# A graph network kernel: column sums of the normalized rows by accumulating copies, and the additions of beta, the attention products and the rounding of routed weights moved to earlier places

**Trace summary.** The page is one execution under the profiler, slowest core; times in us unless marked ns, Lnnn a source line. Parts: engine busy times, 40 slices in busy tenths (PEclk is TensorE's granted clock), DMA queues, the critical chain, the costliest instruction groups (busy, mean ns, idle before and its releaser), DMA issues. The chain is left out here.

```text
span 2762.0 us, 41892 instructions
## 1 busy us (share of the span) xinstructions
PE 2306.8 (84%) x14224; PEld 1641.1 (59%) x14224; DVE 1567.8 (57%) x2963; ACT 1046.1 (38%) x2502; POOL 1435.4 (52%) x1573
## 2 busy tenths in 40 slices
PE   6726999999976999999799997699967440799996
PEld 5714666666753555555445442699954440699996
DVE  7797999999882111111111145455577872477776
ACT  6144555555530001011000002445547541566663
POOL 0066777777605767767376660000051746266666
PEclk9998999999997999999899998899989555899998
DMA  7046888898736666666498960100003321231310
GB/s 237 12 154 244 303 292 315 308 314 296 260 110 228 214 206 202 207 197 195 145 303 294 298 216 9 39 0 0 0 26 87 107 75 55 80 111 55 97 34 3
DMA packets 241309, 436.87 MB, mean 158 GB/s; under 512 B 40982, under 2 KB 202024, under 8 KB 235895
## 3 DMA queue, kind: packets, MB, share of 16 engines
q1 hardware_dynamic: 179448, 241.32, 26.9%
q0 software_dynamic: 54688, 128.21, 14.6%
q10 hardware_dynamic: 7008, 65.21, 6.2%
HBM read 330.07 MB, written 116.37 MB: 162 GB/s over the span
## 5 line engine op out<-in xcount | busy, mean ns | idle before, releaser
L861 POOL DMA_INDIRECT e_row_ring<-table,row_source x620 | 592.6, 956 | 268.4 <-issue 226.1
L1416 POOL DMA_INDIRECT e_row_ring<-table,row_source x360 | 344.3, 957 | 230.9 <-issue 191.1
L965 PE MATMUL ps<-e_counts,x 128*128 128x512 f16 (+1 forms) x1372 | 400.5, 374 | 12.0 <-DMA e_counts<-counts 11.5
L1538 PE MATMUL ps<-e_counts,x 128*128 128x512 f16 (+1 forms) x1568 | 390.8, 374 | 18.6 <-DMA e_counts<-counts 16.8
L805 ACT CAST e_staging<-ps 128x392 f16<-128x392 f32 x640 | 307.8, 487 | 248.4 <-PE ps L956 224.5
L899 DVE TENSOR_TENSOR e_hot_hi<-digits,ps 128x1568 f16<-128x1568 f16 x160 | 284.6, 1779 | 0.0
L956 PEld LDWEIGHTS ps<-e_hot_hi,e_hot_lo 128*128 128x128 f16 x1280 | 178.8, 146 | 139.2 <-ACT e_staging L805 26.0
L965 PE MATMUL ps<-e_counts,agg 128*128 128x512 f16 x980 | 236.1, 382 | 15.3 <-DMA e_counts<-counts 15.3
L956 PE MATMUL ps<-e_hot_hi,e_hot_lo 128*128 128x196 f16 x1280 | 218.5, 257 | 21.3 <-DVE e_hot_hi L899 15.4
L1538 PEld LDWEIGHTS ps<-e_counts,x 128*128 128x128 f16 x1568 | 152.9, 98 | 134.3 <-DMA e_counts<-counts 17.2
L896 DVE TENSOR_TENSOR e_hot_lo<-digits,ps 128x1024 f16<-128x1024 f16 x160 | 194.6, 1216 | 51.8 <-PE ps L956 50.6
(11 more groups left out here) (426 smaller groups left out, 5045.7 us busy)
## 6 DMA issues: line engine op xcount, KB each, us to landing
e_counts<-counts SPq DMA_DIRECT2D x161, 896.0 KB
counts<-e_staging ACTq DMA_DIRECT2D x40, 1568.0 KB
exp_w<-in_ffn_w SPq DMA_DIRECT2D x16, 1024.0 KB
e_row_ring<-table,row_source POOLq DMA_INDIRECT x980
table<-x SPq DMA_DIRECT2D x98, 128.0 KB, 1.9
e_counts<-counts SPq DMA_DIRECT2D x14, 672.0 KB
x<-slots SPq DMA_DIRECT2D x64, 130.0 KB, 5.1
heads_table<-proj_out SPq DMA_DIRECT2D x49, 130.0 KB, 2.6
```

What stands on the lines that cost most here:

```text
L861: nc.gpsimd.indirect_dma_start(out=row_ring[:, x % (row_groups * G), :], out_offset=None, in_=table[:, :], in_offset=bass.IndirectOffsetOn ...
L965: mm = nc.tensor.matmul(block_ps(b, k), own[:, h, half_of(k, half)], ring[:, n % S, 0:tiles_of(b), h % L, :], start=(h == 0 and half == 0) ...
L1416: nc.gpsimd.indirect_dma_start(out=row_ring[:, x % (row_groups * G), :], out_offset=None, in_=table[:, :], in_offset=bass.IndirectOffsetOn ...
L1538: mm = nc.tensor.matmul(block_ps(b, k), m.h[:, h, half_of(k, half)], ring[:, n % S, 0:tiles_of(b), h % L, :], start=(h == 0 and half == 0) ...
```

**Timings so far.**

- time, median of 3: 2762.51 us (2762.14 to 2766.76)
- the profiled execution: 2763.72 us, span 2762.0 us, mean granted TensorE clock 0.922
- busy over the span: PE 2306.8 us (84%), DVE 1567.8 (57%), ACT 1046.1 (38%), POOL 1435.4 (52%)
- normalize and the choice of experts: about 1670 to 1728 us of the span
- fetch and split of the weights: about 1728 to 1746 us
- two_experts: about 1746 to 2032 us
- add_and_project: about 2032 to 2122 us

**Computes.**

```python
x = x + L0_gnn(layernorm(x))                # three graph convolutions, relu between
x = x + L0_ffn(layernorm(x)[None])[0]       # two of 8 experts, for all nodes
x = x + L1_gnn(layernorm(x))                # attention over edges
x = x + L1_ffn(layernorm(x)[None])[0]       # switch, 8 experts

# L0_ffn, with B = 1 (xf: the normalized rows)
logits = mean(xf, axis=0) @ Wr + br
w = softmax(softmax(logits) * scale)        # scale caps the expected loads
top_w, top_i = top_k(w, 2); top_w = softmax(top_w)
h = gelu(xf @ W1[e] + b1[e]); y = h @ W2[e] + b2[e]
out = layer_norm(sum(top_w * y) + xf) * gamma + beta

# L1_gnn: xt = x @ weight, by heads; what is read of each node
alpha_l = (xt.reshape(n, 4, 64) * attn_l).sum(-1)
alpha_r = (xt.reshape(n, 4, 64) * attn_r).sum(-1)
```

**Modification.** In `normalize`, PE no longer multiplies the rows with ones. ACT keeps the turned rows for two tiles and one half of the features at a time, by an Identity activation that also accumulates the sum along the nodes, and DVE reduces these partial sums to the mean as a column, so that `route_all` needs no turning of the mean. The loops of this stage are unrolled and its ring has 8 tiles for 7. In `route_all`, the attention weights, gamma and beta are fetched before the choice; the fetches of the routed weights are issued w1 first, then w2, then the biases, with semaphores of their own; DVE makes the attention products while they are under way, and splits w1 ahead of scaling w2. In `two_experts`, POOL adds beta to each tile of x as soon as DVE has read it. `add_and_project` has none of these steps any more.

```diff
--- before.py
+++ after.py
@@ -45,6 +45,7 @@
 SLOT_WIDTH = 260
 NO_NODE = 8192
 DISPATCH_RING = 14
+NORM_PAIRS = 4
 ROW_BUFFERS = 3
 
 
@@ -621,46 +622,53 @@
 
 def normalize(nc, m, tag):
 
-    R = TILE_RING
+    R = 2 * NORM_PAIRS
+    pairs = ceil_div(m.tiles, 2)
     with Stage(nc) as ctx:
         sem = lambda name: ctx.sem(f"{tag}_{name}")
         ring = ctx.enter_context(nc.sbuf_tensor(f"{tag}_ring", [P, R, D], F32))
-        rows_ready, turned, turned_kept, sums_done = sem("rows"), sem("turned"), sem("turned_kept"), sem("sums")
+        col_sums = ctx.enter_context(nc.sbuf_tensor(f"{tag}_col_sums", [P, DK, pairs], F32))
+        rows_ready, turned, turned_kept, summed = sem("rows"), sem("turned"), sem("turned_kept"), sem("summed")
         block = ctx.enter_context(nc.Block())
 
-        def turned_ps(j):
-            return m.ps[:, j, 0:D].rearrange("p (k n) -> p k n", k=DK)
+        def turned_ps(t):
+            return m.ps[:, t % R, 0:D].rearrange("p (k n) -> p k n", n=P)
+
+        def pair_ps(i, k, n):
+            first = 2 * i % R
+            return m.ps[:, first:first + n, k * P:(k + 1) * P]
 
         @block.vector
         def _(dve):
-            def rows(t, j, again, round_):
-                if again:
-                    dve.wait_ge(turned, t + (1 - R))
-                nc.vector.tensor_scalar(ring[:, j, :], tile_of(m.x, t), m.mean[:, ds(t, 1)], m.scale[:, ds(t, 1)],
+            for t in range(m.tiles):
+                if t >= R:
+                    dve.wait_ge(turned, t + 1 - R)
+                nc.vector.tensor_scalar(ring[:, t % R, :], m.x[:, t, :], m.mean[:, t:t + 1], m.scale[:, t:t + 1],
                                         ALU.subtract, ALU.mult).then_inc(rows_ready, 1)
-            tile_loop(dve, m.tiles, [(0, rows)])
-            dve.wait_ge(turned, m.tiles)
-            nc.vector.tensor_scalar(m.mean_row[0:1, :], m.ps[0:1, R, 0:D], 1.0 / m.nodes, None, ALU.mult)
+            dve.wait_ge(turned_kept, pairs * DK)
+            nc.vector.reduce_sum(m.mean_col[:], col_sums[:], AX.X).then_inc(summed, 1)
+            dve.wait_ge(summed, 1)
+            nc.vector.tensor_scalar(m.mean_col[:], m.mean_col[:], 1.0 / m.nodes, None, ALU.mult)
 
         @block.scalar
         def _(act):
-            def keep(t, j, again, round_):
-                act.wait_ge(turned, t + 1)
-                nc.scalar.copy(m.agg[:, :, ds(t * P, P)], turned_ps(j)).then_inc(turned_kept, 1)
-            tile_loop(act, m.tiles, [(0, keep)])
+            for i in range(pairs):
+                n = min(2, m.tiles - 2 * i)
+                act.wait_ge(turned, 2 * i + n)
+                for k in range(DK):
+                    nc.scalar.activation(m.agg[:, k, 2 * i * P:(2 * i + n) * P].rearrange("p (t n) -> p t n", n=P),
+                                         pair_ps(i, k, n), ACT.Identity,
+                                         accum_out=col_sums[:, k, i:i + 1]).then_inc(turned_kept, 1)
 
         @block.tensor
         def _(pe):
-            def turn(t, j, again, round_):
+            for t in range(m.tiles):
                 pe.wait_ge(rows_ready, t + 1)
-                if again:
-                    pe.wait_ge(turned_kept, t + (1 - R))
-                nc.tensor.matmul(m.ps[0:1, R, 0:D], m.ones[:, 0:1], ring[:, j, :], start=not again and j == 0,
-                                 stop=False, skip_group_check=True)
+                if t >= R:
+                    pe.wait_ge(turned_kept, ((t - R) // 2 + 1) * DK)
                 for k in range(DK):
-                    last = nc.tensor.transpose(turned_ps(j)[:, k, :], ring[:, j, k * P:(k + 1) * P], m.ident[:])
+                    last = nc.tensor.transpose(turned_ps(t)[:, k, :], ring[:, t % R, k * P:(k + 1) * P], m.ident[:])
                 last.then_inc(turned, 1)
-            tile_loop(pe, m.tiles, [(0, turn)])
 
 
...
@@ -1733,7 +1741,7 @@
     with Stage(nc) as ctx:
         sem = lambda name: ctx.sem(f"route_{name}")
         buf = lambda name, shape, dt=F32: ctx.enter_context(nc.sbuf_tensor(f"route_{name}", shape, dt))
-        wr, br, mean_col = buf("wr", [P, DK, E]), buf("br", [1, E]), buf("mean_col", [P, DK])
+        wr, br = buf("wr", [P, DK, E]), buf("br", [1, E])
         row, tmp, prob = buf("row", [1, E]), buf("tmp", [1, E]), buf("prob", [1, E])
         over, ratio, expd = buf("over", [1, E]), buf("ratio", [1, E]), buf("expd", [1, E])
         rev_i, rev = buf("rev_i", [1, E], I32), buf("rev", [1, E])
@@ -1742,8 +1750,12 @@
         choice_f, choice, share = buf("choice_f", [1, 2]), buf("choice", [1, 2], I32), buf("share", [1, 4])
         shares, b2_rows = buf("shares", [P, 2]), buf("b2_rows", [P, 2, D])
         w1, w2 = buf("w1", [P, 2, DK, m.hidden0]), buf("w2", [P, 2, m.hidden0 // P, D])
+        H = m.heads
+        attn, prod = buf("attn", [P, 2, D]), buf("attn_prod", [P, D])
+        attn_landed, prod_made, wa_made = sem("attn_landed"), sem("prod_made"), sem("wa_made")
         rounded, w2_scaled = sem("rounded"), sem("w2_scaled")
-        loaded, turned, col_ready, scored = sem("loaded"), sem("turned"), sem("col_ready"), sem("scored")
+        w1_fetched, w2_fetched = sem("w1_fetched"), [sem(f"w2_fetched{n}") for n in range(2)]
+        loaded, scored = sem("loaded"), sem("scored")
         chain, exp_asked, exp_done, rev_made = sem("chain"), sem("exp_asked"), sem("exp_done"), sem("rev_made")
         chosen, share_ready, spread, fetched = sem("chosen"), sem("share_ready"), sem("spread"), sem("fetched")
         block = ctx.enter_context(nc.Block())
@@ -1752,20 +1764,26 @@
         def _(sp):
             sp.dma_start(wr[:], a["ffn0_wr"].rearrange("(k p) e -> p k e", p=P)).then_inc(loaded, 16)
             sp.dma_start(br[:], a["ffn0_br"].rearrange("(o e) -> o e", o=1)).then_inc(loaded, 16)
+            sp.dma_start(m.gat_w[:, :, 0:D], a["gat_w"].rearrange("(k p) n -> p k n", p=P)).then_inc(attn_landed, 16)
+            for side, name in enumerate(("gat_l", "gat_r")):
+                sp.dma_start(attn[:, side, :], a[name].rearrange("h d -> (h d)").partition_broadcast(P))\
+                    .then_inc(attn_landed, 16)
+            sp.dma_start(m.gamma[:], a["ffn0_gamma"].partition_broadcast(P)).then_inc(fetched, 16)
+            sp.dma_start(m.beta[:], a["ffn0_beta"].partition_broadcast(P)).then_inc(fetched, 16)
             sp.wait_ge(chosen, 1)
-            for n in range(2):
-                e = sp.value_load(choice[0:1, n:n + 1], min_val=0, max_val=E - 1)
+            picked = [sp.value_load(choice[0:1, n:n + 1], min_val=0, max_val=E - 1) for n in range(2)]
+            for n, e in enumerate(picked):
                 sp.dma_start(w1[:, n, :, :], a["ffn0_w1"][ds(e, 1), :, :]
-                             .rearrange("o (k p) f -> p (o k) f", p=P)).then_inc(fetched, 16)
+                             .rearrange("o (k p) f -> p (o k) f", p=P)).then_inc(w1_fetched, 16)
+            for n, e in enumerate(picked):
                 sp.dma_start(w2[:, n, :, :], a["ffn0_w2"][ds(e, 1), :, :]
-                             .rearrange("o (k p) f -> p (o k) f", p=P)).then_inc(fetched, 16)
+                             .rearrange("o (k p) f -> p (o k) f", p=P)).then_inc(w2_fetched[n], 16)
+            for n, e in enumerate(picked):
                 sp.dma_start(m.f0_b1[:, n, :], a["ffn0_b1"][ds(e, 1), :, :]
                              .rearrange("o p f -> p (o f)")).then_inc(fetched, 16)
                 sp.dma_start(b2_rows[:, n, :], a["ffn0_b2"][ds(e, 1), :]
                              .rearrange("o d -> (o d)").partition_broadcast(P)).then_inc(fetched, 16)
-            sp.dma_start(m.gamma[:], a["ffn0_gamma"].partition_broadcast(P)).then_inc(fetched, 16)
-            sp.dma_start(m.beta[:], a["ffn0_beta"].partition_broadcast(P)).then_inc(fetched, 16)
-            sp.wait_ge(fetched, 16 * 10)
+            sp.wait_ge(fetched, 16 * 6)
 
         @block.gpsimd
         def _(pool):
@@ -1774,14 +1792,9 @@
 
         @block.tensor
         def _(pe):
-            for k in range(DK):
-                last = nc.tensor.matmul(m.ps[:, 0, k:k + 1], m.mean_row[0:1, k * P:(k + 1) * P], m.ones[0:1, 0:1],
-                                        start=True, stop=True)
-            last.then_inc(turned, 1)
-            pe.wait_ge(col_ready, 1)
             pe.wait_ge(loaded, 32)
             for k in range(DK):
-                last = nc.tensor.matmul(m.ps[0:1, 1, 0:E], mean_col[:, k:k + 1], wr[:, k, :], start=(k == 0),
+                last = nc.tensor.matmul(m.ps[0:1, 1, 0:E], m.mean_col[:, k:k + 1], wr[:, k, :], start=(k == 0),
                                         stop=(k == DK - 1))
             last.then_inc(scored, 1)
             pe.wait_ge(share_ready, 1)
@@ -1796,7 +1809,7 @@
             act.wait_ge(exp_asked, 3)
             nc.scalar.activation(share[0:1, 1:2], share[0:1, 0:1], ACT.Exp).then_inc(exp_done, 1)
 
-            act.wait_ge(fetched, 16 * 10)
+            act.wait_ge(w1_fetched, 32)
```

(62 more changed lines are left out.)

**Predicted.** Every touched stage lies on the path, with differing bounds: PE in normalize, then ACT; fetch waits in route_all; PE in two_experts. Savings 13 + 2 + 3.5 + 8 + 9.5 - 4 = 32 us give 2731 us, range 2719 to 2744.

**After the run.** Change in run time: -1.6%.

| | before | after |
|---|---|---|
| time, median | 2763.16 us (2762.14 to 2766.76, 4 runs) | 2718.56 us (2714.74 to 2722.01, 4 runs) |
| profiled execution, span | 2762.0 us | 2718.3 us |
| ratio to before | | 0.9836, 95% interval 0.9824 to 0.9848 |

The kernel got 44.6 us faster. The forecast was 32 us faster, 2731 us with a range of 2719 to 2744; the time lies 0.44 us under that range.

The account below looks back on a forecast made before the run.

Parts of the forecast that it names:

- stages forecast at nothing: two_experts, where POOL's additions should hide, and all unchanged stages behind: 0 us each.
- ACT's time for a tile of normalize: normalize: without the products with ones ACT bounds at 0.56 to 0.67 us a tile, taken as 0.63; 13 us saved.
- the transposes that stay: normalize: with the products with ones gone, PE keeps only the transposes, 0.44 us a tile.
- The turning of the mean row: route_all: turning the mean row goes, about 2 us of short dependent steps, an estimate.
- The fetch of the routed weights: route_all: w1 comes alone first, its splitting overlaps w2's fetch, attention products fit in the wait; 3.5 us saved.
- No cost in two_experts: two_experts: PE is busy throughout and DVE about half, so POOL's additions should hide; 0 us.
- The way to a slower kernel: two_experts: POOL's additions double DVE's splits, PE stalls, its clock halves; costs 45 us, ends at 2776; slower chance 0.02.
- add_and_project, 13.5 us forecast: add_and_project: 8 us for the head plus 9.5 for slowed additions, less 4 for PE's half clock.
- The serial head: add_and_project: 4.07 us of waiting for the fetch and about 4 us of eight preparing steps go; 8 us saved.
- The contention: add_and_project: DVE's addition to x takes 0.95 us beside POOL's additions, 0.47 after; about 20 tiles, 9.5 us saved.
- the 4 us taken off: add_and_project: PE starts at half clock, which may bind the first tiles once DVE is faster; 4 us less saved.

**Why the prediction was wrong.**

The forecast had the right direction and named the main causes; it named 32 us where 44.6 were measured, and 2718.56 us lies just under its range of 2719 to 2744. The distance to the range is smaller than the spread of the executions (2714.74 to 2722.01 us), but the terms behind it were off by more: normalize gave 13.4 us more than forecast and add_and_project 4.3 more, route_all 2.1 less, and 3.9 us were lost in stages forecast at nothing. So the sum looks better than its terms.

**The main cause of the outcome, and the step that failed: ACT's time for a tile of normalize.** The main cause is that PE no longer multiplies the normalized rows with a column of ones, which had made it the bound of that stage at 0.89 us a tile; what was mis-sized is the pace of the next bound. The step was to price a tile on ACT at 0.63 us once the products were gone, by adding the recorded durations of a copy (0.37 us or more) and of an accumulator read (0.19). Measured, ACT starts an activation every 0.36 us with the read included, and one activation falls on each tile. The records run from start to end of each instruction, and the next one starts before that end. The stage went from 47.3 to 20.9 us: 26.4 us, more than half of the kernel's gain, against 13 forecast. With the products put back on PE and all else of the change kept, the stage took 47.4 us again and the kernel 2742.98 us, so without removing them nothing is gained there. Its size hangs on ACT's spacing: with the accumulator left out, in one execution, the stage took 17.8 us, so the reads cost it 3.1 us in all, where 49 times 0.19 would be 9.3. How much of the 26.4 us needs tiles taken in pairs was not run by itself; from the last, unpaired tile, whose two activations start 0.25 us apart, about 7 us is an estimate.

PE was priced too high in the same way, at 0.44 us a tile for the transposes that stay. With the products put back, a tile's transposes began 0.36 us ahead of the next product, and without the products PE kept up with ACT at 0.36 us. Had ACT alone been priced at 0.36, the forecast's bound would have been PE at 0.44, a gain of 22 us and not 26.4. (The forecast's 43.7 us for 49 tiles before is 43.6 by its own 0.89.)

The profile before showed part of this. It had ACT's copy at 0.37 us with 0.52 us of waiting, but no ACT in normalize that ran without waiting, and so no spacing to read. The routing row that gave the 0.19 us stands 0.20 us behind the start of an activation recorded at 0.30, which is the overlap. Its read starts at 1723.98:

```profile
1723.78 0.30 ACT L1794 ACTIVATE route_expd<-route_row,route_peak 1x8 f32<-1x8 f32 x1 [2.39 <-DVE route_peak L1817]
```

On PE the product with ones (0.59 us) and the two transposes (0.44) add up to 1.03 us in a tile of 0.89.

The Trainium skill, "Perfetto Trace Analysis", section "Per-instruction lifecycle: what the profiler-reported window actually captures", says that the window reported for a DVE or ACT instruction ends with the acknowledged write, while the next instruction may already begin to read its data earlier. By that, durations of neighbours overlap and do not add up; these traces agree, with recorded 0.40 and 0.22 us for an activation and its read that together take ACT 0.36.

**The turning of the mean row, 2 us forecast, gave nothing.** From the start of route_all to DVE's first step on the scores it took 2.0 us before (1718.4 to 1720.44) and 2.2 after (1692.0 to 1694.18). Before, two dependent steps stood there, but beside the fetch of the scoring weights and bias, for which PE waits either way; the first line is of the kernel before, the second of the changed one:

```profile
1720.16 0.24 PE L1784 MATMUL ps<-route_wr,route_mean_col 128*1 128x8 f32 x4 [1.19 <-DMA route_br<-in_ffn_br]
...
1693.90 0.25 PE L1797 MATMUL ps<-route_wr,mean_col 128*1 128x8 f32 x4 [5.29 <-DMA route_br<-in_ffn_br]
```

**The fetch of the routed weights, 3.5 us forecast, measured 3.4.** The forecast expected a shorter wait with w1 fetched alone first, and its splitting to overlap the fetch of w2. ACT's wait fell from 11.65 to 6.24 us, 5.4 us less, and 1.9 of it went back: from ACT's first rounding to PE's first product of two_experts it took 9.8 us before (1738.99 to 1748.79) and 11.7 after (1707.33 to 1719.01), as DVE now splits w1 ahead of scaling w2 and ACT waits 3.02 us for that scaling. The forecast named no such loss, so its closeness is in part luck. No run parts what came of fetching gamma and beta earlier from what came of w1 first. That the attention products fit into the wait is shown: with them moved back to add_and_project, route_all took 27.1 us against 27.0.

**No cost in two_experts: right within what can be told.** POOL's additions slowed what DVE ran beside them: its biasing took 686 ns in the mean for 418, its row making 618 for 408, and DVE was busy 169 us for 146 while PE worked. The stage took 285.2 us with them and 285.9 with them moved away; before it took 283.9, and that difference stays open. PE is busy throughout there and DVE had the time to spare. The way to a slower kernel that the forecast feared, in which DVE's splits double and PE's clock falls, did not come: a split of the hidden rows took 689 ns, as without the additions (691), and the granted clock was 0.99. The Trainium skill, "SBUF — State Buffer", section "Who interferes with whom", says that GpSimd and DVE share one pair of ports, that a DVE instruction with two SBUF inputs contends with a GpSimd instruction that reads SBUF, and that one with at most one such input does not, outside the modes that use both ports, which tensor_scalar among others may enter. The slowed addition to x in add_and_project reads two tiles, and the statistics beside it stayed at 0.41 us, which agrees; whether the row making, with one tile as input, ran in such a mode no run here shows. The scaling of agg by gamma has two SBUF inputs as well. With the additions put back beside the projection it took 0.94 us in the first tiles and then stayed at 0.46, while the addition to x took 0.95: from there on the block falls on one of two such instructions of a tile.

**add_and_project, 13.5 us forecast, measured 17.8.** Two of three terms were right. The serial head was put at 8 us, and putting the attention products back there made the stage 8.6 us longer. The contention was put at 20 tiles of 0.48 us, 9.5 us; before, the 49 additions to x were busy 32.1 us and after 23.3, a difference of 8.8, from 19 slowed tiles. The term that failed is the 4 us taken off because PE starts the stage at half clock, 1.2 GHz. PE did start at half clock: the granted clock was 0.50 up to 2014 us and 1.00 from 2016 on. But DVE began a tile every 1.30 us already at 2014 us, when two transposes still took 0.63 us, and as often at 2018 us, when they took 0.44. DVE set the pace at either clock. Counted from the stage's start, DVE's last addition to x began 18.4 us earlier than before and the stage ended 17.8 earlier, so at most 0.6 us was held back behind DVE, by whatever cause.

Moving beta back to this stage while the attention products stayed ahead cost 11.7 us, more than the 8.8 above. In the kernel before, POOL had a start of 8 us, while DVE waited and prepared, in which its additions cost little (DVE's first preparing product took 0.90 us for 0.43): without that start 24 tiles are slowed for 19. Both moves together saved 17.8 us of the stage, where one by one, each out of the changed kernel, they are worth 20.3 us of it (18.2 by the kernel's time).

**The unchanged stages** took 2.6 us longer in the profiled execution, which no theory explains. Of the six traces the changed kernel's has the longest, 636.3 us, and the others have 633.6 to 634.9.

**What to carry to other kernels.**

Before pricing an engine that will become the next bottleneck, take the spacing of the starts of its instructions where they run back to back, not the sum of their durations; if no such stretch exists, give the range the lower bound that full overlap allows. Here an accumulator output of an activation that had to be made anyway cost the stage 3.1 us, where the same sum as a product on PE, which then set the pace, cost it 26.5. Work of POOL that slows DVE belongs into a stage where another engine is the bound, and a serial head of a stage belongs into an earlier wait. Where two such moves touch one stage, price the second with the first already made.

**What was not expected of the hardware.**

With the wait gone, ACT's records grew through the stage, an activation from 0.38 to 0.70 us and a read from 0.19 to 0.53, while the spacing stayed at 0.36 us; with the products put back, where ACT waits for PE after each pair, they stayed at 0.38 and 0.20. With the accumulator left out an activation's record grew from 0.38 to 0.54 us while ACT caught up, and was back at 0.38 when its pairs came 0.64 us apart. Why the records grow no run shows. The mean of a group (520 ns for the activation) is therefore no price of an instruction on an engine that runs without waits.
